# Tile loops of the dispatch stage and the combine stage taken apart and put together one tile shifted

**Profile.** The page is one execution under the profiler, slowest core; times in us unless marked ns, Lnnn a source line. Parts: engine busy times, 40 slices in busy tenths (PEclk is TensorE's granted clock), DMA queues, the critical chain, the costliest instruction groups (busy, mean ns, idle before and its releaser), DMA issues. The chain is left out here.

```text
span 4389.3 us, 32833 instructions; the slowest of 8 cores (4364.1 to 4389.3 us)
## 1 busy us (share of the span) xinstructions
PE 2577.9 (59%) x11572; PEld 1207.1 (28%) x11776; DVE 974.5 (22%) x2012; ACT 618.7 (14%) x1181; POOL 547.2 (12%) x1021
## 2 busy tenths in 40 slices
PE   4256444344333656656556478887699965444554
PEld 0222122121111222222222133333244433223222
DVE  1533222222544222222222200000400011121111
ACT  0101111111111111111111022222000001111111
POOL 4000000000000111111111145555100000000000
PEclk6567555565676877777877789998799987666666
DMA  9130111112111111111111332222622221211111
GB/s 127 53 51 20 24 24 29 34 34 43 58 58 44 36 36 41 43 36 36 36 36 48 69 81 68 66 67 69 126 76 75 76 63 58 67 58 58 58 58 62
DMA packets 138942, 241.76 MB, mean 55 GB/s; under 512 B 34967, under 2 KB 80279, under 8 KB 137758
## 3 DMA queue, kind: packets, MB, share of 16 engines
q0 software_dynamic: 78864, 138.49, 13.9%
q1 hardware_dynamic: 59918, 101.16, 7.7%
HBM read 201.85 MB, written 83.89 MB: 65 GB/s over the span
## 5 line engine op out<-in xcount | busy, mean ns | idle before, releaser
L1069 PE MATMUL pH<-slots_fm,w_bf 128*128 128x512 bf16 x2007 | 456.8, 385 | 103.4 <-DMA h_sp<-hbuf 56.0
L1156 PE MATMUL pP<-w_bf,hblk 128*128 128x512 bf16 x2007 | 453.9, 385 | 37.3 <-DVE w_bf L1134 19.9
L98 POOL DMA_DIRECT2D h_sp<-hbuf x512 | 272.0, 539 | 288.2 <-ACT hbuf L1080 277.5
L997 PE MATMUL pDs<-xn_tm,atm 128*128 128x512 bf16 x993 | 285.8, 453 | 33.8 <-DVE atm L989 31.0
L925 PE MATMUL pL<-xn_fm,sefs 128*128 128x512 bf16 x994 | 270.5, 434 | 53.7 <-DVE sefs L916 51.4
L1069 PEld LDWEIGHTS pH<-slots_fm,w_bf 128*128 128x128 bf16 x2048 | 197.9, 98 | 362.0 <-issue 138.8
L1156 PEld LDWEIGHTS pP<-w_bf,hblk 128*128 128x128 bf16 x2048 | 199.3, 98 | 293.0 <-issue 58.8
L1277 PE MATMUL pO<-proc_sm,w_smb 128*128 128x512 bf16 x992 | 252.9, 419 | 22.0 <-DVE w_smb L1266 21.2
L98 POOL DMA_DIRECT2D L_sp<-lch x256 | 136.3, 541 | 942.2 <-ACT lch L956 907.5
L949 ACT ACTIVATE ach<-pL,colA,rscale_all 128x512 bf16<-128x512 f32 x128 | 97.8, 773 | 896.2 <-DVE colA L938 896.2
L980 PE MATMUL pAt<-ident_bf_s,ach 128*128 128x128 bf16 x512 | 64.7, 306 | 254.9 <-ACT ach L949 224.7
(11 more groups left out here) (185 smaller groups left out, 2374.4 us busy)
## 6 DMA issues: line engine op xcount, KB each, us to landing
L_sp<-lch POOLq DMA_DIRECT2D x256, 128.0 KB, 3.0
h_sp<-hbuf POOLq DMA_DIRECT2D x512, 64.0 KB, 1.8
lblk<-L_sp SPq DMA_DIRECT2D x8, 4096.0 KB, 16.1
se_st<-slot_embeds POOLq DMA_DIRECT2D x32, 512.0 KB, 3.6
wsl<-wmod POOLq DMA_DIRECT2D x96, 128.0 KB, 8.4
xst<-x SPq DMA_DIRECT2D x16, 512.0 KB, 3.5
xrs<-x SPq DMA_DIRECT2D x16, 512.0 KB, 4.3
x_sp<-x2b POOLq DMA_DIRECT2D x16, 512.0 KB, 5.0
```

Source lines behind the costliest of these rows:

```text
L98: self.ops[eng].append(lambda e: e.dma_start(dst, src).then_inc(h, 16))
L997: e.matmul(pDs[half][:, 0:512], a_tm[buf][:, nt * 128:(nt + 1) * 128], xn_tm[:, nt * D + half * 512:nt * D + half * 512 + 512], start=(nt ...
L1069: e.matmul(pH[pbase + q][:, 0:512], w1_bf[:, j * HID + hc * 128:j * HID + (hc + 1) * 128], slots_fm[:, j * S + hf * 2048 + q * 512: j * S ...
L1156: e.matmul(pP[2 * (st % 2) + half][:, 0:512], h_blk[blk % 2][:, hc * HBW + st * 128: hc * HBW + (st + 1) * 128], w2_bf[:, hc * D + half * ...
```

**Old kernel.**

- time, median of 2 runs: 4426.44 us (4386.18 to 4466.70)
- the profiled execution: 4390.91 us, span 4389.3 us
- granted TensorE clock of the 8 cores, mean over the span: 0.749 to 0.784
- TensorE matmul busy: 2577.9 us (59%)
- VectorE, ScalarE busy: 974.5 us (22%), 618.7 us (14%)
- dispatch stage, logits `pL` (L925), 994 matmul records: busy 270.5 us, mean 434 ns
- dispatch stage, slots `pDs` (L997), 993 matmul records: busy 285.8 us, mean 453 ns
- combine stage, output `pO` (L1277), 992 matmul records: busy 252.9 us, mean 419 ns
- longest waits of ScalarE in the dispatch stage: exponentials for the maximum: 896.2 us

**Task.**

```python
xn = rms_norm(x, gamma_x)
se = rms_norm(slot_embeds, gamma_slot)
logits = jnp.einsum('bsd,etd->bset', xn, se)
dispatch = jax.nn.softmax(logits, axis=1)              # over the tokens
slots = jnp.einsum('bsd,bset->betd', xn, dispatch)
h = jax.nn.gelu(slots @ w1, approximate=False)
processed = h @ w2
combine = jax.nn.softmax(logits.reshape(b, s, e * t), axis=-1)   # over the slots
out = jnp.einsum('bnd,bsn->bsd', processed.reshape(b, e * t, d), combine)
...
x = x + gb * out
```

**Modification.** The body of the dispatch loop becomes `p2_front` (up to the logits' store) and `p2_back` (from the transposes of the exponentials on). The loop runs the front of tile `sc` and then the back of tile `sc - 1`. The body of the combine loop becomes `p5_lstage` (load, logit transposes, softmax), `p5_wt` (weight transposes and their copies) and `p5_combine` (matmuls and output). Small columns get two places each, by the parity of the tile. Buffers and the other operations stay as they were.

```diff
+            def p2_front(sc):
...
-                    P.wait("tensor", "v", sfold_last)
-                    P.wait("tensor", "v", sfm_m[-1])
+                    P.wait("tensor", "v", sfold_m[sc - 1])
+                if sc >= 2:
+                    P.wait("tensor", "v", sfm_m[sc - 2])
...
-                P.wait("vector", "s", aemk[-1])
-                P.runf("vector", lambda e: e.reduce_sum(
-                    colB[:, 12:13], colB[:, 8:12], AX.X))
-                m_rd = P.run("vector", lambda e: e.reciprocal(
-                    colB[:, 12:13], colB[:, 12:13]), "v")
+                P.wait("vector", "s", aemk)
+                P.runf("vector", lambda e, p=p: e.reduce_sum(
+                    colC[:, 10 + p:11 + p], colB[:, 8 + p:12 + p], AX.X))
+                rdcol[sc] = P.run("vector", lambda e, p=p: e.reciprocal(
+                    colC[:, 10 + p:11 + p], colC[:, 10 + p:11 + p]), "v")
...
+            def p2_back(sc):
+                P.wait("tensor", "s", aemk_l[sc])
...
+            atev_prev = [None]
+            for sc in range(SC):
+                p2_front(sc)
+                if sc >= 1:
+                    p2_back(sc - 1)
+            p2_back(SC - 1)
...
+            def p5_lstage(nt):
+                nb, ti = nt // 2, nt % 2
+                p = 4 * (nt % 2)
+                if ti == 0:
+                    if nb >= 2:
+                        P.wait("sync", "t", ltile_done[(nb - 2) * 2 + 1])
+                    lb_mk[nb] = P.dma("y", l_blk[nb % 2][:].rearrange(
+                        "p (c w) -> p c w", w=NBW),
+                        dr["L_sp"][nb].rearrange("(c p) w -> p c w", p=128))
...
+            def p5_wt(nt):
+                P.wait("tensor", "s", st5["mw"][nt])
+                wtr_ev = st5["wtrv"][nt - 1] if nt >= 1 else None
+                for pk in range(4):
+                    mk = None
+                    if pk >= 2 or nt >= 1:
+                        P.wait("tensor", "v", wtr_ev)
...
+            def p5_combine(nt):
+                p = 4 * (nt % 2)
+                P.wait("tensor", "v", st5["wtrv"][nt])
+                if nt >= 1:
+                    P.wait("tensor", "v", oev_tile[nt - 1])
...
+            for nt in range(NT):
+                p5_lstage(nt)
+                if nt >= 1:
+                    p5_combine(nt - 1)
+                p5_wt(nt)
+            p5_combine(NT - 1)
```

More of the change, by code:

```diff
@@ L888, in build @@
             P.wait("vector", "v", m_gpre)
[L890 to L896, removed]
+            sev_m = [None] * SC
+            lmk_hist = [None] * SC
+            aemk_l = [None] * SC
+            lev_l = [None] * SC
+            atr_hist = [None] * SC
+            dis_m = [None] * SC
+            disv = [None] * SC
+            sfm_m = [None] * SC
+            sfold_m = [None] * SC
+            stm_hist = [None] * SC
+            lsp_l = [None] * SC
+            rdcol = [None] * SC
+            def p2_front(sc):
                 buf = sc % 2
@@ L911, in build @@
                         "t" if j == DJ - 1 else None)
-                sev_m.append(mk)
+                sev_m[sc] = mk
                 P.wait("vector", "t", mk)
@@ L915, in build @@
                     P.wait("vector", "t", lmk_hist[sc - 2])
-                sfold_last = P.runf("vector", lambda e, buf=buf: e.tensor_tensor(
+                sfold_m[sc] = P.runf("vector", lambda e, buf=buf: e.tensor_tensor(
                     se_fs[buf][:, 0:1024], pSe[:, 0:1024],
                     gpre[:, 0:1024], ALU.mult), "v")
-                P.wait("tensor", "v", sfold_last)
+                P.wait("tensor", "v", sfold_m[sc])
                 if sc >= 1:
-                    P.wait("tensor", "s", lev_last)
+                    P.wait("tensor", "s", lev_l[sc - 1])
                 lmk = None
@@ L924, in build @@
                     for nb in range(4):
-                        lmk = P.run("tensor", lambda e, buf=buf, j=j, nb=nb: e.matmul(
+                        lmk = P.run("tensor", lambda e, buf=buf, j=j, nb=nb:
+                                    e.matmul(
                             pL[nb][:, 0:512],
@@ L930, in build @@
                             "t" if (j == DJ - 1 and nb == 3) else None)
-                lmk_hist.append(lmk)
+                lmk_hist[sc] = lmk
+                p = 4 * (sc % 2)
                 P.wait("vector", "t", lmk)
                 for nb in range(4):
[L934 to L937, removed]
@@ L938, in build @@
-                m_bias = P.run("vector", lambda e, sc=sc: e.tensor_scalar(
-                    colA[:, 13:14], colA[:, 12:13], rscale_all[:, sc:sc + 1], -1.0,
-                    ALU.mult, ALU.mult), "v")
+                    P.runf("vector", lambda e, nb=nb, p=p: e.reduce_max(
+                        colA[:, 8 + p + nb:9 + p + nb], pL[nb][:, 0:512], AX.X))
+                P.run("vector", lambda e, p=p: e.reduce_max(
+                    colC[:, 8 + p:9 + p], colA[:, 8 + p:12 + p], AX.X))
+                m_bias = P.run("vector", lambda e, sc=sc, p=p: e.tensor_scalar(
+                    colC[:, 9 + p:10 + p], colC[:, 8 + p:9 + p],
+                    rscale_all[:, sc:sc + 1], -1.0, ALU.mult, ALU.mult), "v")
@@ L941, in build @@
                 P.wait("scalar", "v", m_bias)
                 if sc >= 2:
-                    for mkk in lsp_last[sc - 2]:
+                    for mkk in lsp_l[sc - 2]:
                         P.waitm("scalar", mkk)
                     P.wait("scalar", "t", atr_hist[sc - 2])
-                aemk = []
+                aemk = None
                 for nb in range(4):
-                    aemk.append(P.runf("scalar", lambda e, buf=buf, nb=nb, sc=sc:
-                                       e.activation(
+                    aemk = P.runf("scalar", lambda e, buf=buf, nb=nb, sc=sc, p=p:
+                                  e.activation(
@@ L950, in build @@
                         a_ch[buf][:, nb * 512:(nb + 1) * 512], pL[nb][:, 0:512],
-                        AF.Exp, bias=colA[:, 13:14],
+                        AF.Exp, bias=colC[:, 9 + p:10 + p],
                         scale=rscale_all[:, sc:sc + 1],
-                        accum_out=colB[:, 8 + nb:9 + nb]), "s"))
+                        accum_out=colB[:, 8 + p + nb:9 + p + nb]), "s")
+                aemk_l[sc] = aemk
+                lev = None
                 for nb in range(4):
-                    lev_last = P.runf("scalar", lambda e, buf=buf, nb=nb, sc=sc:
-                                      e.activation(
+                    lev = P.runf("scalar", lambda e, buf=buf, nb=nb, sc=sc:
+                                 e.activation(
@@ L959, in build @@
                         "s" if nb == 3 else None)
-                P.wait("vector", "s", aemk[-1])
-                P.runf("vector", lambda e: e.reduce_sum(
-                    colB[:, 12:13], colB[:, 8:12], AX.X))
-                m_rd = P.run("vector", lambda e: e.reciprocal(
-                    colB[:, 12:13], colB[:, 12:13]), "v")
[L965 to L970, removed]
+                lev_l[sc] = lev
+                P.wait("vector", "s", aemk)
[3 more added lines that the diff above has]
+                    colC[:, 10 + p:11 + p], colC[:, 10 + p:11 + p]), "v")
+                P.wait("gpsimd", "s", lev)
+                lsp_l[sc] = [P.dma("g", dr["L_sp"][nb8, sc * 128:(sc + 1) * 128, :],
+                                   l_ch[buf][:, nb8 * 256:(nb8 + 1) * 256])
+                             for nb8 in range(NBL)]
+            def p2_back(sc):
+                buf = sc % 2
+                p = 4 * (sc % 2)
+                P.wait("tensor", "s", aemk_l[sc])
                 if sc >= 1:
-                    P.wait("tensor", "v", dis_last)
+                    P.wait("tensor", "v", disv[sc - 1])
+                atev = None
                 for pk in range(2):
                     mk = None
-                    if pk == 1 or sc >= 1:
+                    if pk == 1:
                         P.wait("tensor", "v", atev)
+                    elif sc >= 1:
+                        P.wait("tensor", "v", atev_prev[0])
                     for t8 in range(8):
@@ L984, in build @@
                     if pk == 1:
-                        atr_hist.append(mk)
+                        atr_hist[sc] = mk
                     P.wait("vector", "t", mk)
@@ L991, in build @@
                         "v")
+                atev_prev[0] = atev
                 P.wait("tensor", "v", atev)
@@ L1002, in build @@
                             "t" if (nt == NT - 1 and half == 1) else None)
-                dis_m.append(dmk)
+                dis_m[sc] = dmk
                 P.wait("vector", "t", dmk)
@@ L1006, in build @@
                     P.wait("vector", "t", stm_hist[sc - 2])
+                P.waitm("vector", ("v", rdcol[sc]))
                 for half in range(2):
-                    P.runf("vector", lambda e, buf=buf, half=half: e.tensor_scalar(
+                    P.runf("vector", lambda e, buf=buf, half=half, p=p:
```

(158 more changed lines are left out.)

**Forecast.** TensorE's list, by how long it stands still, was taken to set the end in both stages. About -211, -16 and -23 us, summed as -250 from the profiled 4391 us, gave about 4140; it took 4150, 8 in 10 between 4090 and 4225.

**Effect.** Run time went down by 5.0%.

| | before | after |
|---|---|---|
| time, median | 4433.44 us (10 runs) | 4178.27 us (11 runs) |
| the profiled execution | 4390.91 us, span 4389.3 us | 4167.49 us, span 4166.0 us |
| dispatch stage, least and most of the 8 cores | 1112.8 to 1115.1 us | 1116.6 to 1119.1 us |
| both expert stages | 1058.2 to 1064.5 us | 1052.5 to 1063.5 us |
| combine stage | 808.5 to 824.5 us | 591.1 to 600.2 us |

The ratio of after to before is 0.9502, with a 95% interval of 0.9485 to 0.9520. (Both medians hold some executions in which one die was disturbed; the ratio leaves them out.) The stages are read from the traces: the dispatch stage from its first transpose to the first `pH` matmul, the combine stage from the start of the last `pP` matmul to the end. So the combine stage brings the whole gain, 224.3 us on the slowest core (824.5 - 600.2).

What follows compares the result with a forecast made beforehand.

Steps and rivals of the forecast that it cites:

- wait for the exponentials: Combine stage: the previous tile's 64 matmuls, about 16 us, replace TensorE's 11.0 us wait; 15 of 16 waits go, -165 us.
- output matmuls' wait for the last weight copy: Combine stage: the matmuls no longer wait for the last weight copy, 1.3 us a tile, about -20 us.
- wait for the block loads: Combine stage: one tile's weight transposes run under each load; some 12 of 18.09 us wait stay, -42 us for seven loads.
- weight transposes' wait for their copies: Combine stage: second transposes wait for the first group's copy, and copies stand behind the output on VectorE; +16 us.
- clock, read from the busy time of output matmuls, logit and weight transposes: Combine stage: shorter idle times may raise the clock, about 1 us a tile, -16 us.
- the strongest argument for slower: Slots, logits and output: denser stream granted only the lower clock, costing 169, 165 and 176 us; about 4660 us; slower: 0.01.
- the sum for the dispatch stage: Dispatch stage: first copy can start at the reciprocal's end, 2232.72 instead of 2233.49 us; -0.75 us a tile, -23 us for 31.

**Why the prediction was right in its time and wrong in one of its two stages.**

The forecast was 4150 us. The profiled execution took 4167.5, the median was 4178.3, and the ratio of 0.9502 is a gain of 5.0%. The terms of the forecast gave about 4140 us; the 27 us by which the profiled execution lies above that are those of the dispatch stage, forecast at -23 us and measured at +4. The main cause is the one that was named: in the combine stage TensorE's list held, in each of 16 tiles, a wait for the exponentials between two groups of matmuls, and the 64 output matmuls of the tile before now stand in that place. That wait went from 175.8 to 11.0 us, and the stage from 824.5 to 600.2 us on the slowest core. With the dispatch loop put back as it was and the combine loop alone shifted, the kernel had a ratio of 0.9515 to the kernel before, and the wait was 11.0 us too.

The terms of the combine stage, as forecast and as read from TensorE's groups before and after:

| term | forecast | measured |
|---|---|---|
| wait for the exponentials | -165 us | 175.8 to 11.0: -164.8 |
| output matmuls' wait for the last weight copy | -20 us | 21.2 to 0.9: -20.3 |
| wait for the block loads | -42 us | 150.2 to 98.7: -51.5 |
| weight transposes' wait for their copies | +16 us | 30.2 to 59.7: +29.5 |
| clock, read from the busy time of output matmuls, logit and weight transposes | -16 us | 252.9 to 231.2, 89.1 to 105.0, 62.2 to 50.4: -17.6 |
| sum | -227 us | -224.7 |

Two sizes were off, in opposite directions, so that the sum came within 3 us is in part luck. The weight transposes wait 13 us more than was thought, since from the second group on each now waits for the copy ahead of it (47 waits for 32), and the first of these copies stands behind the output on VectorE (1.95 us, where other waits are 0.94). And 9.5 us more of the block loads are hidden. The load runs under just these transposes, so that the second follows from the first is likely, but no run tested it.

The clock went the way that was guessed, and not the way of the strongest argument for slower, that a denser stream would be held at the lower of TensorE's two clock levels. Over a pair of tiles of the combine stage the mean granted clock is 0.79 after (72.1 us) and was 0.65 before (102.2 us). The size was a guess too, and as a net sum it came out by luck: the logit transposes got 15.9 us slower, the others 33.5 us faster. Two figures in the argument for slower were off, without weight for the outcome. The busy times of slots and logits were scaled up to 1024 matmuls and that of the output was not; scaled, its term is 168 and not 176 us. And the granted clock of the expert stages, given there as 0.8 to 0.9, is 0.94 over both.

The step that failed is the sum for the dispatch stage, -0.75 us a tile and -23 us in all. The mechanism named for it was right. VectorE works off its list in order, and the sum and reciprocal of one tile, which need its exponentials, stand ahead of the copies of the tile before, for which TensorE waits. So TensorE's wait stayed, 7.67 us for 6.99. With sum and reciprocal moved behind the copies, and nothing else, it fell to 3.41 us, and the stage, 1117 to 1119 us on the 8 cores, to between 1006 and 1019 us. The Trainium skill, "TensorE: Matmul & The Clock Gate", section "Architectural detail: the array is 16× 32×32, not 1× 128×128", says that VectorE's and ScalarE's queues are strictly first in, first out. The trace agrees: the copy started 0.10 us after the reciprocal did, 6.8 us after its data were there.

What was wrong in that sum has two parts:

- The saving of 0.75 us a tile is there, and is given back. From the end of the logits matmuls to the first slots matmul a usual tile takes 10.08 us after and took 10.91 before. But the two matmul groups together take 18.11 us for 17.35, at a lower granted clock: 0.81 and 0.74, where it was 0.84 and 0.78. Of their time 8.13 us lie at 1.2 GHz, where it was 6.59, and the rest at 2.4 GHz. The 1.54 us more, at half the rate, make them 0.77 us longer, which is the whole difference. The usual period is 34.13 to 34.14 us in both kernels, with a mean granted clock of 0.80 in both: the tile holds no more of the low clock than before, but more of it falls on the matmuls. The prediction added up durations read at one state of the clock as if they would stay.
- The start of the stage was left out. The shifted loop runs the fronts of the first two tiles in a row, and on GpSimd's list the second tile's load stood behind the first tile's eight stores, so TensorE waited 18.50 us for it. With the loads put one tile earlier the stage was 11.9 us shorter.

Together: no gain from the usual tiles, a start and an end of the stage that are 8.5 us longer (the first period, and the time from the last tile's first transposes to the stage's last matmul: 77.9 us for 69.4), and 4.6 us less in the 30 periods between, where the kernel before had two periods of 36.57 us and the changed one a single long one, of 36.04. That is the 4 us by which the stage grew.

What stays open is why the period is the same. With 24 extra matmuls in the wait, the slots group got shorter (8.65 us for 9.49) and the logits group longer (9.86 us for 8.62), and the period stayed at 34.13 us. With one copy more on VectorE's list, 0.60 us more on the path, it came back to 34.13 us after a part with some longer periods. With three copies more, 1.80 us, it did not, and nearly all of it was paid. It is shown that the lengths of the matmul groups follow from how much of them lies at 1.2 GHz, and that the extra matmuls brought nothing; why the stretches at 1.2 GHz lie so that the sum stays at 34.13 us is not shown.

**What to carry to other kernels.**

A software pipeline is worth what the lists of all engines allow: shift the loop, then go through each engine's list and look for an instruction of the new tile that waits and stands ahead of one that the old tile needs now; here one such place on VectorE held back about 106 us (1117.9 to 1012.2 us on the mean of the cores), and one on GpSimd 12. Price a hidden wait by the whole wait only where the work put in its place is longer than it, as the 14 us of matmuls over the 11 us softmax here. A saving of under a microsecond in a tile whose matmuls start at the lower clock is not a saving until the matmul groups have been looked at.

**What the runs showed of the hardware that was not expected.**

In the dispatch stage the usual period was 34.13 us in five programs: before, after, with the load put early, with 24 more matmuls a tile, and, in the last part of the stage, with one more copy. From the end of the logits matmuls to the first slots matmul those programs take from 9.68 us (24 more matmuls) to 10.91 us (before), and the mean granted clock of the slots group lies between 0.74 and 0.82. The two matmul groups take 17.35 us with 6.59 of them at 1.2 GHz (before), 17.53 with 6.91 (one copy more), 18.11 with 8.13 (after) and 18.51 with 8.93 (24 more matmuls): take away half of the time at 1.2 GHz, and between 14.04 and 14.08 us are left each time. More matmuls in an idle stretch raised the clock of the group behind it and lowered that of the next one: keeping TensorE busy in one wait out of several did not pay here at all.
